# Writing the rotated queries and keys of an attention stage to DRAM one half of the heads at a time

**Trace summary.** The page is one execution under the profiler, slowest core; times in us unless marked ns, Lnnn a source line. Parts: engine busy times, 40 slices in busy tenths (PEclk is TensorE's granted clock), DMA queues, the critical chain, the costliest instruction groups (busy, mean ns, idle before and its releaser), DMA issues. The chain is left out here.

```text
span 1262.6 us, 19652 instructions
## 1 busy us (share of the span) xinstructions
PE 876.7 (69%) x5056; PEld 497.1 (39%) x5057; DVE 820.5 (65%) x2290; ACT 571.5 (45%) x1045; POOL 404.5 (32%) x457
## 2 busy tenths in 40 slices
PE   2221999422558798878797978784399926759957
PEld 1121888301122233333333333223288813436634
DVE  5555666642948688979787868524566638647655
ACT  0002555630026565656564646671355515525546
POOL 4675566320102020404040402022666621111123
PEclk9999999755759898989898989995599967879979
DMA  9412333216160617262626251000233223212034
GB/s 220 71 49 74 91 89 89 80 56 109 47 118 35 119 38 125 50 126 51 107 45 102 51 94 29 19 26 26 68 94 87 81 94 109 74 43 66 27 91 117
DMA packets 115670, 97.40 MB, mean 77 GB/s; under 512 B 19184, under 2 KB 103152, under 8 KB 113520
## 3 DMA queue, kind: packets, MB, share of 16 engines
q1 hardware_dynamic: 106896, 78.45, 27.6%
q0 software_dynamic: 8704, 18.11, 5.1%
HBM read 54.76 MB, written 41.48 MB: 76 GB/s over the span
## 5 line engine op out<-in xcount | busy, mean ns | idle before, releaser
L1140 DVE TENSOR_REDUCE heads_row_max<-heads_ring_ps 128x2 f32<-128x1024 f32 x256 | 307.0, 1219 | 113.5 <-PE heads_ring_ps L952 87.0
L1076 ACT ACTIVATE heads_prob<-heads_ring_ps 128x1024 f32<-128x1024 f32 x256 | 260.9, 1024 | 221.5 <-PE heads_ring_ps L933 219.4
L952 PE MATMUL heads_ring_ps<-heads_kx,heads_qx 64*128 64x512 f32 x512 | 131.2, 513 | 73.9 <-DMA heads_qx<-heads_kx 61.4
L933 PE MATMUL heads_ring_ps<-heads_qx,heads_kx 64*128 64x512 f32 x512 | 118.1, 465 | 59.8 <-DVE heads_row_max L1140 46.2
L921 PE MATMUL heads_value_ps<-heads_prob,heads_vx 128*32 128x512 f32 x1024 | 145.7, 643 | 9.5 <-ACT heads_prob L1076 9.3
L952 PEld LDWEIGHTS heads_ring_ps<-heads_kx,heads_qx 64*128 64x128 f32 x512 | 50.9, 197 | 208.1 <-issue 152.5
L1306 POOL DMA_INDIRECT moe_b_sorted_x<-route_xn,route_at_now x64 | 66.9, 1045 | 85.9 <-DVE route_at_now L1427 55.9
L933 PEld LDWEIGHTS heads_ring_ps<-heads_qx,heads_kx 64*128 64x128 f32 x512 | 50.0, 195 | 110.9 <-DVE heads_row_max L1140 78.8
L1700 POOL DMA_INDIRECT moe_a_sorted_y<-moe_a_expert_y,moe_a_expert_place x72 | 69.1, 959 | 49.0 <-issue 29.6
L1700 POOL DMA_INDIRECT moe_b_sorted_y<-moe_b_expert_y,moe_b_expert_place x72 | 69.2, 961 | 43.3 <-issue 31.1
L1306 POOL DMA_INDIRECT moe_a_sorted_x<-route_xn,route_at_now x64 | 65.9, 1030 | 32.1 <-issue 24.5
(11 more groups left out here) (309 smaller groups left out, 1882.4 us busy)
## 6 DMA issues: line engine op xcount, KB each, us to landing
heads_qx<-heads_spilled SPq DMA_DIRECT2D x64, 128.0 KB, 4.2
heads_kx<-heads_spilled SPq DMA_DIRECT2D x64, 128.0 KB, 6.2
heads_spilled<-heads_hi SPq DMA_DIRECT2D x24, 256.0 KB
moe_a_expert_x<-moe_a_sorted_x SPq DMA_DIRECT2D x72, 66.0 KB
moe_b_expert_x<-moe_b_sorted_x SPq DMA_DIRECT2D x72, 66.0 KB
heads_result<-moe_a_sorted_y SPq DMA_DIRECT2D x8, 512.0 KB, 6.5
heads_spilled<-heads_lo SPq DMA_DIRECT2D x16, 256.0 KB
ffn_a_result<-moe_b_sorted_y SPq DMA_DIRECT2D x8, 512.0 KB, 4.4
```

Of the source, the lines that this page charges most:

```text
L933: last = nc.tensor.matmul(ring_ps[score_turn(at, n) % 3][:, low, :], rows(kx[at.par], head)[:, c * P:(c + 1) * P], rows(qx[at.par], head), ...
L952: last = nc.tensor.matmul(ring_ps[max_turn(at, n) % 3][:, low, :], rows(qx[at.par], head)[:, tile * P:(tile + 1) * P], rows(kx[at.par], he ...
L1076: nc.scalar.activation(prob[n % 4][:], ring_ps[score_turn(now, n) % 3][:], ACT.Exp, scale=float(DH) ** -0.5).then_inc(exp_done, 1)
L1140: nc.vector.tensor_reduce(row_max[:, half, :, slot % HALF, tile], ring_ps[max_turn(nxt, n) % 3][:], AX_X, ALU.max).then_inc(row_max_done, 1)
```

**Old kernel.**

| what | value |
|---|---|
| median of 3 runs | 1264.18 us (1261.8 to 1265.92) |
| profiled execution, time | 1264.35 us |
| its span | 1262.6 us |
| busy: PE / DVE / ACT / POOL | 876.7 / 820.5 / 571.5 / 404.5 us |
| mean granted TensorE clock | 0.882 of full speed |
| hardware DMA queue (q1) | 106896 packets, 78.45 MB |

**Computes.**

```python
q = jnp.transpose(qkv[:, :, 0], (0, 2, 1, 3))
k = jnp.transpose(qkv[:, :, 1], (0, 2, 1, 3))
...
q = _apply_rope(q, cos, sin)
k = _apply_rope(k, cos, sin)
scores = jnp.einsum('bhqd,bhkd->bhqk', q, k) / math.sqrt(D_HEAD)
probs = jax.nn.softmax(scores, axis=-1)
out = jnp.einsum('bhqk,bhkd->bhqd', probs, v)
```

**Patch.** Each write of the spill covers one half of the partitions (64 of 128) instead of all of them, so a unit has ten writes instead of five, with the same bytes and addresses. The negated maxima go from their tile straight into the two rows of `qx`; the DRAM buffer `max_spilled` and its semaphores are gone, and the next `negate` waits for the placement of the unit before instead.

```diff
-        max_spill_done = [sem(f"max_spill_done{half}") for half in range(2)]
-        max_spilled = nc.dram_tensor(f"{name}_max_spilled", [2, 2, 2, HALF, NT, P], F32).ap()
-        SPILLS, EXPANDS = 5 * 16, 10 * 16
+        SPILLS, EXPANDS = 10 * 16, 10 * 16
...
                     sp.wait_ge(m_negated, at.u * 2 + half + 1)
-
-                    sp.dma_start(max_spilled[at.par, half].rearrange("a s i q -> (a s i) q"),
-                                 neg_max[half][:].bitcast(F32)).then_inc(max_spill_done[half], 16)
-                    sp.wait_ge(max_spill_done[half], 16 * (at.u + 1))
                     for par in range(2):
                         row = 64 * par + MAX_ROW
                         sp.dma_start(qx[at.par][row:row + 1, half * HALF:(half + 1) * HALF, :].bitcast(F32),
-                                     max_spilled[at.par, half, par].rearrange("s i q -> s (i q)").unsqueeze(0)
-                                     ).then_inc(m_placed[at.par][half], 16)
+                                     neg_max[half][16 * par:16 * par + 16, :].bitcast(F32)).then_inc(m_placed[at.par][half], 16)
...
                         for part, source in enumerate((hi[n], lo[n], hi[n])[:2 + n]):
-                            sp.dma_start(spilled[at.par, n, :, part].rearrange("a d s t -> a (d s) t"),
-                                         source[:].bitcast(F32)).then_inc(spill_done[at.par], 16)
+                            for par in range(2):
+                                sp.dma_start(spilled[at.par, n, par, part].rearrange("d s t -> (d s) t"),
+                                             source[64 * par:64 * par + 64, :].bitcast(F32)).then_inc(spill_done[at.par], 16)
...
                     dve.wait_ge(m_turned, at.u * 2 + half + 1)
 
-                    dve.wait_ge(max_spill_done[half], 16 * at.u)
+                    dve.wait_ge(m_placed[1 - at.par][half], 32 * (at.pair + at.par))
```

**After the run.** The edit saved 3.3% of the run time.

The changed kernel takes 1223.2 us (median of 4 runs, 1217.48 to 1224.39), the kernel before beside it 1263.27 us: a ratio of 0.9669, 95% interval 0.9639 to 0.9700, some 40 us less. The traced execution is the fastest of the four, 1217.48 us with a span of 1215.7 us, so its gain of 46.9 us is some 7 us above the median's.

A forecast was written before the change was run, and what follows sets the result against it. The slow spill, delaying the expansion on SyncE's queue, was taken as the bound. Gains of 15, 23 and 12 us sum to 50 us, with 2 us possible either way: 1213 us forecast, range 1200 to 1230.

The forecast's parts named there:

- the mechanism: Heads-stage spill: writes with two rows outermost use two engines of sixteen; with 64 rows they should spread as reads do.
- the first unit's expansion: TensorE's first wait in the heads stage, at unit 0: about 15 us of its 38.3 us should be won.
- the expansions behind it: TensorE's waits for the expansion at the six later boundaries should vanish, the expansion being issued earlier: 23 us.
- the maxima: TensorE's waits for the maxima: they skip a DRAM round trip and the queue behind a late expansion, 12 us.
- Filling the pipeline: Start of the heads stage, unit 0: about 15 us won, a spill's last three buffers taking about 6 us, not 20.
- The later boundaries: Six unit boundaries after unit 0's first wait: TensorE's waits for the expansion, 23 us, should be lost entirely.
- VectorE's reductions as the next limit: In the heads stage, about 2 us of the gain may be lost to VectorE's reductions.
- The clock: TensorE keeping its clock across the unit boundaries may gain some 2 us more.
- The way to a slower time: Halved spill writes stay on few engines, five more issues a unit cost 22 us less the maxima's 12: 1274 us; slower 0.03.

**Why the prediction was right, and which term of it was too large.**

The prediction was 1213 us, with 1200 to 1230 as the range; 1223.2 us came. The direction, the mechanism and the range held. The sum was 50 us (15 for the first unit's expansion, 23 for the expansions behind it, 12 for the maxima) and 40 were measured.

**The cause.** The write of a spill had the half of the heads, of length two, as its outermost dimension, and the tails of the spill that were read show a DMA share of 0.12 to 0.13, that of two engines of sixteen. Cut into halves with 64 rows outermost, the first unit's tail has 0.80, and the expansion is issued 3.0 us after the last write instead of 20.5 us. That this, and not the number of writes, is the cause was shown by running ten writes of the same size that were cut by columns and kept the two outermost: share 0.14, 1268.29 us, nothing gained. The halved writes alone, with the maxima by way of DRAM as before, took 1221.72 us, all of the gain.

The Trainium skill has the rule, on the page "DMA: Bandwidth & Descriptors", section "Why a DMA increments its semaphore by 16 and not by 1": the number of engines is the largest one, up to 16, that divides the size of the outermost dimension (leaving out those of size one) in both access patterns. The shares agree: 128 rows against 2 would make two engines, 0.125, and 0.12 to 0.14 was seen.

**Filling the pipeline: right, and the larger part.** The prediction gave about 15 us to unit 0, with some 6 us for the last three buffers of a spill; they took 5.4 us from their first issue to the expansion (274.30 to 279.75), before 23.1 us (273.54 to 296.60). TensorE's first wait went from 38.3 to 20.6 us, 17.7 us. The next wait stands where the scores of unit 0 and the max pass of unit 1 begin. It was 13.3 us with that for the maxima, and 12 us of it were gained. With halved writes for these two units only, and the maxima direct for all, the kernel took 1231.13 us, 33 us below the kernel before. In these two waits the other engines had little to do: in the kernel before TensorE, VectorE, ScalarE and GpSimd are all idle from 283 to 290 us, and VectorE stands idle for 12.8 us before the reduction that ends the second wait:

```profile
365.64 1.23 DVE L1140 TENSOR_REDUCE heads_row_max<-heads_ring_ps 128x2 f32<-128x1024 f32 x1 [12.82 <-PE heads_misc_ps L959]
```

So they were worth nearly their length.

**The later boundaries: waits of 22 us removed, 10 to 16 us gained.** This is the step that failed. The prediction took 23 us for the expansion and 12 us for the maxima as time to win, each wait at its full length, and left 2 us for VectorE's reductions as the next limit. Of the 35.4 us that were read, 13.3 us lay at the boundary of unit 0, and the other 22.1 us at the six boundaries behind it. There the waits did vanish, but the traced execution gained only 16 us, and by the medians (40.1 us, less the 29.8 us of the filling in the traces) about 10. TensorE's waits for VectorE's reductions rose from 40.3 to 52.0 us instead. The table has the starts of the negation of the maxima at the boundary that begins each unit's scores, in us, from VectorE's timelines. The changed kernel's first write of the spill is 0.7 us later than that of before, so up to the boundary of unit 0 the filling gained 29.8 us.

| boundary | before | changed | gain so far |
|---|---|---|---|
| unit 0 | 366.79 | 337.69 | 29.10 |
| unit 1 | 430.49 | 396.31 | 34.18 |
| unit 2 | 492.97 | 456.38 | 36.59 |
| unit 3 | 559.13 | 517.60 | 41.53 |
| unit 4 | 623.62 | 581.67 | 41.95 |
| unit 5 | 687.99 | 645.94 | 42.05 |
| unit 6 | 753.16 | 708.08 | 45.08 |
| unit 7 | 813.00 | 767.89 | 45.11 |

These waits of TensorE were not idle time of VectorE. From the boundary of unit 2 on VectorE works through the routing choice of the expert layer, 13 small operations, while TensorE waits. The kernel before at the boundary of unit 4, VectorE (start, duration; idle before it in brackets):

```profile
616.78 1.23 DVE L1140 TENSOR_REDUCE heads_row_max<-heads_ring_ps 128x2 f32<-128x1024 f32 x1 [1.73 <-PE heads_ring_ps L952]
617.92 0.18 DVE L1372 COPY heads_router_logit<-heads_misc_ps 128x32 f32<-128x32 f32 x1
...
620.71 0.16 DVE L1396 TENSOR_SCALAR heads_router_clamped<-heads_router_top 128x8 f32<-128x8 f32 x1
622.48 1.23 DVE L1140 TENSOR_REDUCE heads_row_max<-heads_ring_ps 128x2 f32<-128x1024 f32 x1 [1.60 <-PE heads_misc_ps L959]
```

And TensorE there, with its two waits of 3.8 us together:

```profile
618.70 0.49 PE L952 MATMUL heads_ring_ps<-heads_kx,heads_qx 64*128 64x512 f32 x2 [1.73 <-DMA heads_qx<-heads_kx]
621.25 0.80 PE L933 MATMUL heads_ring_ps<-heads_qx,heads_kx 64*128 64x512 f32 x2 [2.05 <-DMA heads_qx<-heads_max_spilled]
```

The changed kernel at the same boundary, VectorE and then TensorE:

```profile
576.53 1.23 DVE L1134 TENSOR_REDUCE heads_row_max<-heads_ring_ps 128x2 f32<-128x1024 f32 x1 [1.74 <-PE heads_ring_ps L946]
577.67 0.18 DVE L1366 COPY heads_router_logit<-heads_misc_ps 128x32 f32<-128x32 f32 x1
...
580.47 0.17 DVE L1390 TENSOR_SCALAR heads_router_clamped<-heads_router_top 128x8 f32<-128x8 f32 x1
580.54 1.22 DVE L1134 TENSOR_REDUCE heads_row_max<-heads_ring_ps 128x2 f32<-128x1024 f32 x1
```

```profile
581.81 0.50 PE L927 MATMUL heads_ring_ps<-heads_qx,heads_kx 64*128 64x512 f32 x2 [1.85 <-DVE heads_row_max L1134]
```

From one reduction to the next 5.70 us passed before and 4.01 us after: the choice, about 3 us, is now the bound, and TensorE waits behind it. Only 1.7 us are won where 3.8 us of waits went. At the boundary of unit 1, which has no choice yet, the kernel before left VectorE idle for 4.81 us:

```profile
429.35 1.23 DVE L1140 TENSOR_REDUCE heads_row_max<-heads_ring_ps 128x2 f32<-128x1024 f32 x1 [4.81 <-PE heads_misc_ps L959]
```

Between the boundaries of unit 0 and unit 1 5.1 us were won, for 4.1 us of waits that went. The later gains in the table are uneven, from 0.1 us (unit 5) to 4.9 us (unit 3) over the boundaries of units 2 to 6. What makes them so is not shown, beyond a fall of the clock at the boundary of unit 3, which is told at the end.

Two runs that moved the choice to step 6 of the next iteration bear this out. In the kernel before the move cost 18 us (1265.78 to 1283.96 us): inside the wait the choice had cost little. In the changed kernel the same move cost nothing that can be measured (1226.09 us, ratio 0.9676 beside 0.9669), since there it holds TensorE up at either place, 1.85 us at the boundary and 2.26 us at step 6. With the choice outside the wait in both, the change is worth 57.9 us (1283.96 less 1226.09), with it inside 40. But 57.9 us is more than the 53.1 us of waits for transfers that went in all, so in the kernel before the move cost more than the 3 us of work that it laid open. The half iteration behind the boundary of unit 3, from one negation to the next, became 39.92 us long at a granted clock of 0.91 (561.17 to 601.09), where it had taken 35.42 us at 0.97. How the surplus divides between the clock and VectorE is not shown.

**The clock: not separated.** The prediction left 2 us for a TensorE that keeps its clock. In the traced executions the mean granted clock rose from 0.882 to 0.900, and TensorE's busy time fell from 876.7 to 869.4 us. About half of that rise follows from the shorter filling alone, by an estimate: a span of 1262.6 us at 0.882 less 29.8 us at 0.50, the clock of those waits, has a mean of 0.891. The clock still fell at some boundaries of the changed kernel. How much of the 40 us it is worth, no run separates.

**The way to a slower time** that was named, halves that stay on few engines while five more issues a unit cost 22 us, did not come for the change itself. The ten writes cut by columns were writes of that kind, and with them the kernel took only some 4 us longer (1268.29 us, 1264.16 us for the kernel before beside it).

**What to carry to other kernels.**

In this kernel a transfer with two rows outermost in one of its patterns showed a DMA share of 0.12 to 0.14, two sixteenths. Where a tail shows so small a share, look at the pattern before the bytes, and try to cut along a short outermost dimension so that a long one comes to stand there. A wait of one engine is worth its length only where the other engines are idle too: before it is added to a sum, read what they do inside it, for that work stays on the path when the wait goes. While this pipeline filled, little ran beside the transfer, and there nearly the whole wait counted.

**What the runs showed of the hardware.**

The clock fell at a boundary of the changed kernel that has no wait for a transfer. These are its stretches at the boundary of unit 3: bounds, length, the busy time of TensorE, of its weight loads, of VectorE, ScalarE and GpSimd, and then the granted clock, DMA share and GB/s:

```profile
508.00:512.00 4.00, 3.95 (x30) 2.00 (x26) 2.68 (x4) 2.62 (x4) 0.00 (x0) 1.00 0.00 0
512.00:516.00 4.00, 3.14 (x17) 0.89 (x17) 3.19 (x12) 2.05 (x2) 0.00 (x0) 0.78 0.68 119
516.00:520.00 4.00, 3.41 (x15) 2.10 (x12) 2.94 (x7) 1.61 (x2) 0.00 (x0) 0.50 1.03 131
520.00:524.00 4.00, 4.00 (x17) 1.45 (x18) 1.92 (x2) 1.12 (x2) 0.00 (x0) 0.50 1.01 238
524.00:528.00 4.00, 4.00 (x25) 1.55 (x22) 2.88 (x3) 2.67 (x4) 1.29 (x1) 0.94 0.41 114
```

TensorE was granted 0.50, the level of 1.2 GHz, from about 514 to 524 us. It had been busy for 3.95 us of the 4 us before, was busy for 3.14 to 4.00 us of each of these stretches, and waited for no transfer. At the boundary of unit 4 the fall was smaller (0.81 and 0.76 in two stretches of 4 us). The half iteration behind the slow boundary, from one negation to the next, took 36.70 us at a mean clock of 0.91 (517.60 to 554.30), and the same work in the kernel before 35.42 us at 0.97 (559.13 to 594.55). A boundary without the long wait is thus not yet a boundary at full clock.
